# Four residual convolution layers on one core: the last residual addition on VectorE, and another order of the row-sum products

### What does this kernel compute?

```python
x = x + _L0_conv_ref(_gn(x), ...)   # convolution with weights mixed per sample
x = x + _L1_conv_ref(_gn(x), ...)   # circular convolution
x = x + _L2_conv_ref(_gn(x), ...)   # convolution in the frequency domain
x = x + _L3_conv_ref(_gn(x), ...)   # quantised convolution

def _L3_conv_ref(x, weight_int8, scale_weight, bias):
    n = 2.0 ** (ACTBIT - 1) - 1.0
    x_cl = jnp.transpose(x, (0, 2, 3, 1))
    scale_input = jnp.max(jnp.abs(x_cl)) / 2.0 ** (ACTBIT - 1)
    x_q = jnp.round(jnp.clip(x_cl / scale_input, -n, n))
    acc = conv3x3(x_q, weight_int8)
    return acc * (scale_input * scale_weight) + bias
```

### What does the change do?

In the last stage the addition of the input moves from GpSimd to VectorE: one operation per step over 1024 elements instead of two over 512, four steps behind the quantising of the same block, after the quantising of the current one. GpSimd is left with one memset. In the second stage the row sums take their 12 products in another order: the array half changes at every product instead of at every third. What is summed stays the same.

```diff
             def row_sums(e, p):
 
-                for b in range(CB):
-                    to = ps_sum[e][64 * (b % 2):64 * (b % 2) + 64, 0:W]
-                    row = xp[:, :, p_slot(e, order[p]), b, DATA:DATA + W]
+                for pair in range(2):
                     for n, (w, d) in enumerate(((0, 0), (0, 1), (1, 0))):
-                        last = nc.tensor.matmul(to, rowf[:, CB * order[p] + b, w, :], row[:, d],
-                                                start=p == 0 and b < 2 and n == 0,
-                                                stop=p == NQ - 1 and b > 1 and n == 2, skip_group_check=True)
+                        for half in range(2):
+                            b = 2 * pair + half
+                            last = nc.tensor.matmul(ps_sum[e][64 * half:64 * half + 64, 0:W],
+                                                    rowf[:, CB * order[p] + b, w, :],
+                                                    xp[:, d, p_slot(e, order[p]), b, DATA:DATA + W],
+                                                    start=p == 0 and pair == 0 and n == 0,
+                                                    stop=p == NQ - 1 and pair == 1 and n == 2, skip_group_check=True)
...
         @block.gpsimd
         def _(pool):
-            pool.sem_inc(added, 2 * XS)
             nc.gpsimd.memset(hq[:], 0.0).then_inc(cleared, 1)
-            with pool.Fori(0, T // 2) as u:
-                for k in range(TWO):
-                    for j in range(2):
-                        hold(pool, evac, (u * TWO + k) * 2 + j + 1 + BANKS, gate)
-                        to = ys[:, k % SLOTS, 2 * j:2 * j + 2, :]
-                        nc.gpsimd.tensor_tensor(to, to, xs[:, k, 2 * j:2 * j + 2, :], ALU.add).then_inc(added, 1)
 
         @block.vector
         def _(dve):
             dve.sem_inc(quant, 2)
-            with dve.Fori(0, T // 2) as u:
-                for k in range(TWO):
-                    at = u * TWO + k
-                    dve.wait_ge(scaled, at + 1)
-                    nc.vector.tensor_scalar(xf[:, k % 2], xf[:, k % 2], ROUND, ROUND + LEVELS, ALU.add, ALU.min
-                                            ).then_inc(rounded, 1)
-                    dve.wait_ge(rounded, at + 1)
-                    dve.wait_ge(conv_done, (at - NQ) * 2 + 2 + FREE)
-                    nc.vector.tensor_scalar(xq[:, k % NQ], xf[:, k % 2], ROUND - LEVELS, ROUND, ALU.max, ALU.subtract
-                                            ).then_inc(quant, 1)
+            dve.sem_inc(added, 2 * XS)
+
+            def quantise(u, k):
+                at = u * TWO + k
+                dve.wait_ge(scaled, at + 1)
+                nc.vector.tensor_scalar(xf[:, k % 2], xf[:, k % 2], ROUND, ROUND + LEVELS, ALU.add, ALU.min
+                                        ).then_inc(rounded, 1)
+                dve.wait_ge(rounded, at + 1)
+                dve.wait_ge(conv_done, (at - NQ) * 2 + 2 + FREE)
+                nc.vector.tensor_scalar(xq[:, k % NQ], xf[:, k % 2], ROUND - LEVELS, ROUND, ALU.max, ALU.subtract
+                                        ).then_inc(quant, 1)
+
+            def add_input(u, k):
+                dve.wait_ge(evac, (u * TWO + k) * 2 + 2 + BANKS)
+                nc.vector.tensor_tensor(ys[:, k % SLOTS], ys[:, k % SLOTS], xs[:, k], ALU.add).then_inc(added, 2)
+
+            def step(u, k, first, last):
+                stage(quantise, u, k, 0, first, TWO)
+                stage(add_input, u, k, LAG, first, TWO)
+
+            body = steps(step, LAG, TWO, lambda u: None)
+            with dve.Fori(0, T // 2 - 1) as u:
+                body(u, False)
+            body(T // 2 - 1, True)
```

### Where does the old version spend its time?

How to read it: one execution, slowest core, us unless ns; L and a number is a source line. 1 busy time by engine, 2 the same in 40 slices (tenths; PEclk the granted TensorE clock), 3 DMA queues, 4 the chain that set the end, 5 groups by cost and what they waited for, 6 DMA issues and landing times. The chain is left out here.

```text
span 6832.5 us, 182269 instructions
## 1 busy us (share of the span) xinstructions
PE 6128.1 (90%) x63538; PEld 3842.0 (56%) x63602; DVE 5285.5 (77%) x7748; ACT 3636.9 (53%) x5338; POOL 2379.3 (35%) x2204
## 2 busy tenths in 40 slices
PE   5999999996999999997199999999999999788888
PEld 2444444443444444443088888888888888633333
DVE  5899998985666666665787878787878788799998
ACT  5666666643444444442255555555545555377777
POOL 2000000001000000000355555555545555499999
PEclk9999999998999999998599999999999999899999
DMA  5666666655666666663177878887877788699998
GB/s 174 219 219 218 219 219 217 216 177 171 203 198 202 198 201 203 198 201 121 32 164 158 168 159 166 158 168 158 166 155 167 159 165 166 151 327 332 332 331 306
DMA packets 1011934, 1343.00 MB, mean 197 GB/s; under 512 B 652781, under 2 KB 658159, under 8 KB 1010927
## 3 DMA queue, kind: packets, MB, share of 16 engines
q1 hardware_dynamic: 861806, 897.60, 50.9%
q10 hardware_dynamic: 149504, 437.14, 19.5%
HBM read 543.31 MB, written 536.87 MB: 158 GB/s over the span
## 5 line engine op out<-in xcount | busy, mean ns | idle before, releaser
L514 PE MATMUL c_ps<-c_xp,c_wt 128*128 128x512 f16 (+1 forms) x9216 | 2180.9, 382 | 144.5 <-DMA c_hp<-c_xp 73.8
L514 PEld LDWEIGHTS c_ps<-c_xp,c_wt 128*128 128x128 f16 x9216 | 894.0, 98 | 1241.5 <-issue 182.8
L1122 PE MATMUL fl_pm<-mix,fl_z 128*128 128x128 f16 (+1 forms) x24576 | 1143.7, 207 | 3.2 <-issue 3.2
L1122 PEld LDWEIGHTS fl_pm<-mix,fl_z 128*128 128x128 f16 x24576 | 1088.1, 99 | 60.5 <-issue 16.9
L758 DVE SCALAR_TENSOR_TENSOR c_ys<-c_ps,c_xs 128x512 f32<-128x512 f32 x1024 | 684.1, 686 | 533.7 <-PE c_ps L522 532.9
L1287 POOL TENSOR_TENSOR fl_xp<-fl_sd,fl_xp 128x512 f16<-128x512 f32 x512 | 594.7, 1162 | 881.5 <-ACT fl_xp L1197 880.7
L1554 POOL TENSOR_TENSOR qc_ys<-qc_ys,qc_xs 128x512 f32<-128x512 f32 x512 | 851.4, 1700 | 16.5 <-ACT qc_ys L1532 16.4
L522 PE MATMUL c_ps<-c_hp,c_wt 96*128 96x512 f16 (+1 forms) x3072 | 844.0, 383 | 0.0
L1281 POOL TENSOR_TENSOR fl_sd<-fl_xn 128x256 f32<-128x256 f32 x1024 | 724.5, 729 | 327.6 <-ACT fl_xn L1241 256.1
L1137 PE MATMUL fl_pi<-fl_idft,fl_yt 128*128 128x256 f16 x6144 | 814.4, 273 | 0.0
L740 DVE TENSOR_TENSOR c_xp<-c_xf,c_xp 128x1024 f16<-128x1024 f32 x512 | 624.7, 1220 | 185.3 <-ACT c_xp L604 135.5
(11 more groups left out here) (169 smaller groups left out, 8078.5 us busy)
## 6 DMA issues: line engine op xcount, KB each, us to landing
x<-c_ys ACTq DMA_DIRECT2D x512, 512.0 KB, 4.0
c_xs<-in_x SPq DMA_DIRECT2D x256, 512.0 KB, 4.3
c_xs<-x SPq DMA_DIRECT2D x256, 512.0 KB, 4.2
fl_xs<-x SPq DMA_DIRECT2D x1024, 128.0 KB, 3.1
x<-fl_ys ACTq DMA_DIRECT2D x512, 256.0 KB, 4.0
qc_xs<-x SPq DMA_DIRECT2D x256, 512.0 KB, 5.2
out<-qc_ys SPq DMA_DIRECT2D x256, 512.0 KB, 4.3
c_hp<-c_xp SPq DMA_DIRECT2D x1024, 32.5 KB, 2.4
```

The lines of the kernel that those rows point to most:

```text
L514: nc.tensor.matmul(ps[i % BANKS][:, :, to], wt[:, we, w, :], xp[:, d, slot, 2 * j:2 * j + 2, frm], start=s == 1 and n == 0, stop=False)
L1122: last = nc.tensor.matmul(bank[:, i0:i1, h, :], z[:, k % 2, d, b, h, shift:shift + 128], mix[:, w, g, 64 * c0:64 * c1], start=shift == 1 a ...
```

### How fast was the old version?

| | before |
|---|---|
| median of 3 runs | 6837.97 us (6835.13 to 6840.24) |
| the profiled execution | 6834.27 us, span 6832.5 us |
| TensorE busy | 6128.1 us (90%) |
| VectorE busy | 5285.5 us (77%) |
| ScalarE busy | 3636.9 us (53%) |
| GpSimd busy | 2379.3 us (35%) |

### Did it help?

The kernel now needs 1.4% less time.

The kernel after the change takes 6743.47 us (median of 4 runs, 6728.06 to 6749.51) against 6837.73 us before (median of 4 runs): a ratio of 0.9859, 95% interval 0.9842 to 0.9876, 94 us less.

The account below looks back on a forecast made before the run. The prediction took GpSimd's additions to pace the last stage, with the DMA engines next, and TensorE to be busy throughout the row sums' stage. 6838 - 30 (last stage) - 4 (row sums) = 6804 us, between 6765 and 6832.

Parts of the forecast that it names:

- The contention: Last stage: a busy GpSimd doubles VectorE's two quantising operations, 1752 and 1515 ns against 861 ns in the first stage.
- VectorE's sum: Last stage, after the change: two quantising operations plus the addition, 2 x 0.86 + 1.22 = 2.94 us per step.
- GpSimd as the pacer: Last stage: GpSimd's 512 additions, 851.4 us, set the pace at 3.39 us for each of 256 steps.
- The next limit: Last stage without GpSimd's additions: DMA engines, busy 0.96, hold a step at 3.25 us; gain about 30 us.
- DMA as the next limit: Last stage: after GpSimd, the DMA engines bound the step, busy 0.96 of the time at 332 GB/s.
- The row sums: Second stage: array halves overlap already, so the new product order brings 0.015 us per step, some 4 us in all.

### Why was the prediction right in direction and wrong in size?

**Main cause of the faster kernel.** In the last stage VectorE and GpSimd held each other up, and together they held a step at 3.35 us. With GpSimd idle, VectorE's two quantising operations fell from 1752 and 1515 ns to 723 and 694 ns; with the addition (1226 ns) VectorE needs 2.64 us per step. The stage then runs at 3.02 us, and went from 882 to 793 us, which is the whole gain. With half of the addition put back on GpSimd the kernel took 6795.6 us against 6743.5, and the second quantising operation took 1.53 to 1.81 us again whenever it was held up behind GpSimd's addition, 0.69 us otherwise.

**The contention: right.** The prediction took the doubled quantising times for the price of a busy GpSimd, and an 861 ns operation of the first stage for their length without it. The times fell further than that, to about 0.7 us. VectorE's sum, forecast as 2.94 us, is 2.64 us; neither sets the pace, so this error cost nothing. The Trainium skill, "SBUF — State Buffer", section "SBUF: two separate sides", says that GpSimd and a VectorE operation in a two-port mode, or with two inputs in SBUF (these only against a GpSimd operation that reads SBUF), share one port pair, which the one that starts first holds for its whole instruction while the other is blocked. The run with half of the addition on GpSimd agrees: an addition of GpSimd's that started first took 1.26 us and the quantising operation behind it 1.80 us, and where the quantising started first it took 0.69 us and the addition 1.73 us. Which mode VectorE was in, no run here shows.

**GpSimd as the pacer: half right.** The prediction read the stage as paced by GpSimd, which was busy throughout. The chain of waits ran through VectorE's quantising instead (43.8% of it on one of its lines): both were nearly full, GpSimd at 199.9 and VectorE at 191.5 of 200 us, each held up by the other. Without that GpSimd's two additions would need about 2.5 us per step (2 x 1.26 us, an estimate from the run with half of the addition) and the two quantising operations 1.4 us. Taking GpSimd away removed both limits at once, so the direction that rested on it was right.

**The next limit: the step that failed.** The prediction said that the DMA engines, busy 0.96 of the time, left room for 4% only, so that a step could not go under 0.96 x 3.39 = 3.25 us, worth 30 us (its own figures give 0.14 us per step and 35 us, a small slip). The step went to 3.02 us, worth 85 to 89 us. The share was no measure of the room: 332 GB/s stood at 0.96 and 370 GB/s at 1.00, so 11% more data took 4% more share. It is not that GpSimd had slowed the transfers: with GpSimd idle and ScalarE made slow by an extra copy, 346 GB/s still showed 0.98 at 144 ns per packet, and with GpSimd busy nearly half of the time 350 GB/s showed 0.98 at 143 ns. At the 332 GB/s of before, this was not measured with GpSimd idle. The Trainium skill, "Perfetto Trace Analysis", section "Identifying the Most-Contended Engine", advises against occupancy for DMA, since 16 engines make it misleading. These runs agree: 332 GB/s stood at 0.96 and 370 GB/s at 1.00.

**DMA as the next limit: right in kind.** Letting the later operations of a step lag one step more changed nothing (6745.4 us), so the length of the circle from quantising through the halo copies to the addition does not set the new pace. Storing half of the output with the same number of DMA instructions brought 6706.6 us, 2.85 us per step; so the amount of data does, at about 370 GB/s. Why the rate ends there, and whether loads, stores and on-chip copies count alike, was not tried.

**The row sums: right in kind.** Their new order was forecast to bring 4 us only, because the halves of the array already overlapped in the old order. With the addition moved and the old order kept the kernel took 6750.2 us (6742.6 to 6751.3) against 6743.5 (6728.1 to 6749.5): no effect that can be told from zero. In the traces the stretch of the row sums is under 2 us shorter with the new order (1595.8 against 1597.5 us), and twelve products take 0.78 us instead of 0.79.

### What carries over to other kernels?

A VectorE operation that takes twice as long as a like one elsewhere in the same trace, beside a busy GpSimd, is worth suspecting of being held up, as it was here; an idle GpSimd can then be worth more than one that shares the work. Do not read the room that DMA has left from the share of busy time, which stood at 0.96 here with 11% to spare. Its GB/s against the highest rate of a run with the same mix of transfers is the better measure; in the last stage of the kernel before, no stretch of 200 us went over 333 GB/s, so the room could not be read from that trace, and the range should have been left open on that side. To tell bandwidth from issuing or from a chain of waits, change the bytes alone and the lag alone.

### What did the runs show of the hardware that was not expected?

Twelve products of 64 columns that alternate between array halves take 0.78 us, and those with three in a row for one half 0.79 us: the order hardly mattered.

The DMA share per GB/s is no constant: 332 GB/s at 0.96, 346 at 0.98, 365 and 370 at 1.00, and 299 at 0.91 with half-sized stores.

VectorE and GpSimd did not slow each other evenly. With half of the addition on GpSimd, the second quantising operation took either 0.69 to 0.70 us or 1.53 to 1.81 us in a stretch of 200 us, and nothing between; the long ones all started while an addition of GpSimd's was under way.

A pair of SyncE's halo issues took 1.14 to 1.65 us in the changed kernel and 1.14 to 1.16 us with half-sized stores: how long an issue takes depends on the data in flight.
